# Attention and soft mixture of experts on eight cores: plain 32-bit products for routing and combining, and another order of the start

### What does this kernel compute?

```python
# x (16, 112, 256), ctx (16, 375, 256); 8 heads of 64; E = 16 experts, S = 64 slots each, F = 512
h = layernorm(x)
q, k, v = heads(h @ Wq), heads(ctx @ Wk), heads(ctx @ Wv)      # W: (256, 512)
x = x + merge(softmax(q @ k.T / 8) @ v) @ Wo + bo
y = layernorm(layernorm(x)) * norm_g + norm_b
se = (layernorm(slot_embeds) * slot_g + slot_b) * scale         # (16, 64, 256)
logits = einsum('bnd,esd->bnes', y, se)
dispatch = softmax(logits, axis=1)                              # over the 112 rows
combine = softmax(logits.reshape(16, 112, 1024), axis=-1)       # over all slots
slots = einsum('bnd,bnes->besd', y, dispatch)
gate = gelu(slots @ Wg[e] + bg[e]);  up = slots @ Wu[e] + bu[e]
eout = (gate * up) @ Wd[e] + bd[e]
return x + combine @ eout.reshape(16, 1024, 256)
```

### What was edited?

- Combine weights, expert outputs, bias sums and their biases are no longer split in halves. The weights and outputs are copied once from PSUM (one sequence or half by ScalarE, the other by VectorE), and the combine is one plain 32-bit matmul in place of three fp32r ones.
- The slot embeddings and the transposed routing input are kept whole too, and the routing logits are plain 32-bit products. Their gain and bias are applied by ScalarE for the even quarters and by VectorE for the odd ones. VectorE, not GpSimd, normalises the embeddings, in between the row maxima.
- At the start the context is loaded as 112 and 13 partitions, the key weights as two halves, which VectorE rounds. The first three key tiles are computed pass by pass: upper x upper for all three, then upper x lower of the context, then lower weights. VectorE normalises x. The table of ScalarE is loaded by an early copy. The warm-up matmuls are 9 and 5 ordinary ones in place of 8 and 10 transposes.

```diff
+    with nc.sbuf_tensor("embeddings", [P, DC, EP, 2 * B, S], F32) as se_plain:
+        pass
     sl_hi, sl_lo = halves("slots", [P, DC, EP, 2 * B, S])
 
 
-    with nc.sbuf_tensor("values_1", [P, B * EP * N], F32) as cmb_plain:
-        pass
-    cmb_hi, cmb_lo = halves("combine", [P, B, EP, N])
+    cmb = sb("combine", [P, B * EP * N])
...
-    x2T_hi, x2T_lo = halves("x2T", [P, DC, N])
+    x2T = sb("x2T", [P, DC, N])
...
-    eo_hi, eo_lo = both((kv_hi, kv_lo), 0, 2, B, D)
-    bd_hi, bd_lo = both((kv_hi, kv_lo), IC * MP + 2 * FC * R, D, rows=E)
-    cs_hi, cs_lo = both((kv_hi, kv_lo), IC * MP + 2 * FC * R + D, B, N, rows=E)
+    eo = cols(kv_plain[:, 0, :], 0, 2, B, D)
+    cmbT = cols(cmb, 0, B, EP, N)
+    cs = sb("comb_sums", [E, B, N])
...
-            sp.dma_start(ctx_in[b], ctx[b].rearrange("(p t) d -> p t d", t=MT)).then_inc(s_ctx_in[b], 16)
+            src = ctx[b].rearrange("(p t) d -> p t d", t=MT)
+            for part in (slice(0, MAIN), slice(MAIN, MK)):
+                sp.dma_start(ctx_in[b][part], src[part]).then_inc(s_ctx_in[b], 16)
...
+        def first_keys(tiles):
+
+            dsts = [take_turn("k", 0, i)[:, 0:MP] for i in tiles]
+            pe.wait_ge(s_wk_hi, DC)
+            pe.wait_ge(s_ctxT_hi, DC)
+            for passed in range(3):
+                if passed == 1:
+                    pe.wait_ge(s_ctxT_lo, DC)
+                elif passed == 2:
+                    pe.wait_ge(s_w_lo[WK], 2)
+                for i, dst in zip(tiles, dsts):
+                    for c in range(DC):
+                        weights = w_cols((w_hi, w_hi, w_lo)[passed], WK, c, i * P, P)
+                        keys = (ctxT_hi, ctxT_lo, ctxT_hi)[passed][0][:, c, :]
+                        mm = pe.matmul(dst, weights, keys, start=passed == 0 and c == 0, stop=passed == 2 and c == DC - 1)
+                    if passed == 2:
+                        mm.then_inc(s_made, 1)
...
-            pe.wait_ge(s_x2T_lo, b + 1)
-            pe.wait_ge(s_seT_lo, 2 * half + 2)
-            product(by_expert(bank(LOGIT_BANKS[b][half], N)), [
-                (x2T_hi[:, c, :], x2T_lo[:, c, :], embedding_columns(sl_hi, 2 * half + c),
-                 embedding_columns(sl_lo, 2 * half + c)) for c in range(DC)]).then_inc(s_lg_t, 1)
+            pe.wait_ge(s_x2T_in, b + 1)
+            for c in range(DC):
+                pe.wait_ge(s_seT_by[c], half + 1)
+            for c in range(DC):
+                mm = pe.matmul(by_expert(bank(LOGIT_BANKS[b][half], N)), x2T[:, c, :], embedding_columns(2 * half + c),
+                               start=c == 0, stop=c == DC - 1)
+            mm.then_inc(s_lg_t, 1)
...
-        warm_up(8)
+        warm_up(9)
         transpose_ctx(0)
-        warm_up(10)
-        project_k(0, 0)
-        project_k(0, 1)
+        warm_up(5)
+        first_keys(range(3))
         transpose_x()
-        project_k(0, 2)
         project_k(0, 3)
         transpose_ctx(1)
         project_q(0)
...
-            pe.wait_ge(s_bd_lo, 1)
-            pe.wait_ge(s_cs_lo, 1)
+            pe.wait_ge(s_bd_in, 16)
+            pe.wait_ge(s_cs, 1)
             for b in range(B):
-                product(bank(OUT_BANKS[b], N)[:, 0:D], [(cs_hi[:, b, :], cs_lo[:, b, :], bd_hi, bd_lo)], last=False)
+                pe.matmul(bank(OUT_BANKS[b], N)[:, 0:D], cs[:, b, :], bd_in[:], start=True, stop=False)
 
         def combine(k):
 
-            pe.wait_ge(s_eo_lo, 2 * k + 2)
+            pe.wait_ge(s_eo_act, 2 * k + 2)
+            pe.wait_ge(s_eo_dve, 2 * k + 2)
+            if k == 0:
+                for b in range(B):
+                    for half in range(2):
+                        pe.wait_ge(*moved("c", b, half))
             for b in range(B):
-                product(bank(OUT_BANKS[b], N)[:, 0:D], [
-                    (cmb_hi[:, b, k, :], cmb_lo[:, b, k, :], eo_hi[:, k % 2, b, :], eo_lo[:, k % 2, b, :])],
-                    first=False, last=k == EP - 1).then_inc(s_cb_t, 1)
+                pe.matmul(bank(OUT_BANKS[b], N)[:, 0:D], cmbT[:, b, k, :], eo[:, k % 2, b, :], start=False,
+                          stop=k == EP - 1).then_inc(s_cb_t, 1)
...
-        load_weight(act, WK, Wk)
+        for c in range(DC):
+            act.dma_start(wraw[:, WK, c * INNER:c * INNER + INNER], Wk[c * P:c * P + P, :]).then_inc(s_wk_in[c], 16)
+        act.wait_ge(s_const, 1)
+        copy(early, minus_half[:, 0:1])
...
-        def embeddings_hi(i):
+        def embeddings(i):
 
             act.wait_ge(s_seT, i + 1)
             act.wait_ge(s_se_g, 2)
-            act.activation(embedding_columns(sl_hi, i), by_expert(bank(SE_BANKS[i % 2])), ACT.Identity,
-                           scale=sg_col[:, i % 2:i % 2 + 1], bias=sb_col[:, i % 2:i % 2 + 1]).then_inc(s_seT_hi, 1)
+            act.activation(embedding_columns(i), by_expert(bank(SE_BANKS[i % 2])), ACT.Identity,
+                           scale=sg_col[:, i % 2:i % 2 + 1], bias=sb_col[:, i % 2:i % 2 + 1]).then_inc(s_seT_by[0], 1)
...
-        def x2T_high(b):
+        def x2T_copy(b):
             act.wait_ge(s_x2T_t, b + 1)
-            copy(x2T_hi[:].rearrange("p c n -> p (c n)"), x2T_in(b)).then_inc(s_x2T_hi, 1)
+            need(act, s_lg_t, 2 * b)
+            copy(x2T[:].rearrange("p c n -> p (c n)"), x2T_in(b)).then_inc(s_x2T_in, 1)
...
-        def combine_hi(b, half):
+        def move_combine(b, half):
             act.wait_ge(s_made, turn("c", b, half))
             src = turn_bank("c", b, half)[:, 0:4 * N].rearrange("p (t n) -> p t n", n=N)
-            copy(cmb_hi[:, b, 4 * half:4 * half + 4, :], src).then_inc(s_rounded, 1)
+            copy(cmbT[:, b, 4 * half:4 * half + 4, :], src).then_inc(s_moved_act, 1)
...
-        def output_hi(e):
+        def move_output(e):
             act.wait_ge(s_dn_t, e + 1)
             need(act, s_cb_t, B * (e // 2 - 1))
             if e == 0:
                 act.wait_ge(s_csum, 1)
-            for b in range(B):
-                done = copy(eo_hi[rows_of(e, b), e // 2 % 2, b, :], bank(DOWN_BANK)[rows_of(e, b), 0:D])
-            done.then_inc(s_eo_hi, 1)
+            rows = rows_of(e, 0)
+            copy(eo[rows, e // 2 % 2, 0, :], bank(DOWN_BANK)[rows, 0:D]).then_inc(s_eo_act, 1)
...
         context_hi(0)
-        weight_hi(WK, slice(0, PIECE // 2))
-        weight_hi(WK, slice(PIECE // 2, PIECE))
-        norm_x()
         weight_hi(WQ)
         keys_hi(0, 0)
+        keys_hi(0, 1)
+        x_hi()
+        keys_hi(0, 2)
         weight_hi(WV)
-        x_hi()
-        keys_hi(0, 1)
-        keys_hi(0, 2)
         context_hi(1)
         keys_hi(0, 3)
...
+        def norm_x():
+            dve.wait_ge(s_x_rs, 1)
+            for b in range(B):
+                dve.tensor_scalar(xn[:, b, :], x_in[:, b, :], meanvar[0:N, b, 0:1], rstd[0:N, b:b + 1],
+                                  ALU.subtract, ALU.mult).then_inc(s_xn, 1)
...
-        def weight_lo(w, columns):
-
-            dve.wait_ge(s_w_hi[w], 2)
-            lower(w_lo[:, w, columns], wraw[:, w, columns], w_hi[:, w, columns]).then_inc(s_w_lo[w], 1)
+        def key_weight_columns(c):
+            return slice(c * INNER, c * INNER + INNER)
+
+        def key_weight_hi(c):
+            dve.wait_ge(s_wk_in[c], 16)
+            columns = key_weight_columns(c)
+            dve.tensor_copy(w_hi[:, WK, columns], wraw[:, WK, columns]).then_inc(s_wk_hi, 1)
+
+        def key_weight_lo(c):
+            dve.wait_ge(s_wk_hi, c + 1)
+            columns = key_weight_columns(c)
+            lower(w_lo[:, WK, columns], wraw[:, WK, columns], w_hi[:, WK, columns]).then_inc(s_w_lo[WK], 1)
...
+        def embedding_norm(tiles):
+            dve.wait_ge(s_se_pow, 1)
+            for t in tiles:
+                dve.tensor_scalar(se_in[:, t, :], se_in[:, t, :], se_mv[:, t, 0:1], se_rstd[:, t:t + 1],
+                                  ALU.subtract, ALU.mult).then_inc(s_se_n, 1)
+
+        def embeddings(i):
+
+            dve.wait_ge(s_seT, i + 1)
+            dve.wait_ge(s_se_g, 2)
+            dve.tensor_scalar(embedding_columns(i), by_expert(bank(SE_BANKS[i % 2])), sg_col[:, i % 2:i % 2 + 1],
+                              sb_col[:, i % 2:i % 2 + 1], ALU.mult, ALU.add).then_inc(s_seT_by[1], 1)
...
-        def output_lo(e):
-            dve.wait_ge(s_eo_hi, e + 1)
+        def move_output(e):
+            dve.wait_ge(s_dn_t, e + 1)
+            need(dve, s_cb_t, B * (e // 2 - 1))
             if e == 0:
-                dve.wait_ge(s_csum, B)
-            for b in range(B):
-                at = rows_of(e, b), e // 2 % 2, b
-                done = lower(eo_lo[at], bank(DOWN_BANK)[rows_of(e, b), 0:D], eo_hi[at])
-            done.then_inc(s_eo_lo, 1)
-
-
+                dve.wait_ge(s_csum, 1)
+            rows = rows_of(e, 1)
+            dve.tensor_copy(eo[rows, e // 2 % 2, 1, :], bank(DOWN_BANK)[rows, 0:D]).then_inc(s_eo_dve, 1)
...
+        key_weight_hi(0)
         statistics_x()
+        key_weight_hi(1)
+        variance_x()
         context_lo(0)
```

(124 more changed lines are left out.)

44 lines of the change are left out of this document (9 added, 35 removed).

### What did one profiled run look like?

One profiled execution on the slowest core, in us unless ns is written; L12 is line 12 of the kernel. 1 busy time (PEld: TensorE's weight loads), 2 busy tenths in 40 slices (PEclk: granted clock), 3 DMA queues, 4 the chain that ended last, 5 costly groups with the idle time before them and its releaser, 6 DMA issues.

```text
span 197.0 us, 3697 instructions; the slowest of 8 cores (192.9 to 197.0 us)
## 1 busy us (share of the span) xinstructions
PE 166.4 (84%) x1016; PEld 139.4 (71%) x1016; DVE 132.2 (67%) x222; ACT 126.5 (64%) x247; POOL 107.6 (55%) x106
## 2 busy tenths in 40 slices
PE   3069589997875995989699999999999999999941
PEld 3159567876665963656478888898888889898831
DVE  0063287756679254787967999968979888895433
ACT  0087324888681054669977898948898788886230
POOL 5057568999997227355505066661656666566000
PEclk9999999999997599699999999999999999999997
DMA  5359889001800399312320638889689988600001
GB/s 100 131 165 242 139 180 303 9 0 15 308 0 3 108 295 342 107 37 75 106 106 4 210 109 298 245 245 316 223 285 309 296 256 285 242 0 5 0 0 47
DMA packets 21543, 30.27 MB, mean 154 GB/s; under 512 B 1722, under 2 KB 12250, under 8 KB 21524
## 3 DMA queue, kind: packets, MB, share of 16 engines
q1 hardware_dynamic: 21252, 29.51, 49.1%
q10 hardware_dynamic: 272, 0.52, 1.1%
HBM read 29.80 MB, written 0.23 MB: 152 GB/s over the span
## 4 chain that ended last, share of the span: by engine, by line
PE 55%; POOL 12%; DMA 10%; DVE 8%; issue 8%; ACT 3%; SPq 2%; DVEq 1%; ACTq 0%; POOLq 0%
PE banks L399 13%; PE banks L401 13%; PE banks L400 13%; DMA weights_raw<-in_L_ffn_slot_embeds 6%; DMA shared<-in_ctx 4%; POOL weights_raw L1403 4%; PE banks L669 4%; PE banks L657 4%; POOL weights_raw L1414 3%; PE banks L514 2%; PE banks L500 2%; POOL weights_lo L1374 2%; PE banks L525 2%; DVE slots_lo L994 2%; POOL slots_lo L1408 2%
## 5 line engine op out<-in xcount | busy, mean ns | idle before, releaser
L1374 POOL TENSOR_TENSOR weights_lo<-weights_raw,weights_hi 128x512 fp32r<-128x512 f32 x44 | 65.1, 1500 | 55.6 <-ACT weights_hi L737 55.6
L737 ACT ACTIVATE weights_hi<-weights_raw 128x1024 fp32r<-128x1024 f32 (+1 forms) x52 | 52.5, 1038 | 2.3 <-PE banks L525 1.9
L994 DVE TENSOR_TENSOR keys_values_lo<-banks,keys_values_hi 64x256 fp32r<-64x256 f32 (+4 forms) x61 | 31.4, 524 | 23.6 <-ACT keys_values_hi L737 22.7
L737 ACT ACTIVATE keys_values_hi<-banks 64x256 fp32r<-64x256 f32 (+4 forms) x61 | 27.4, 462 | 25.0 <-PE banks L401 18.8
L994 DVE TENSOR_TENSOR weights_lo<-weights_raw,weights_hi 128x1024 fp32r<-128x1024 f32 (+1 forms) x27 | 36.1, 1336 | 1.7 <-ACT weights_hi L737 1.7
L400 PE MATMUL banks<-weights_lo,slots_hi 128*128 128x512 f32 x64 | 25.2, 393 | 0.0
L401 PE MATMUL banks<-weights_hi,slots_lo 128*128 128x512 f32 x64 | 25.1, 393 | 0.0
L399 PE MATMUL banks<-weights_hi,slots_hi 128*128 128x512 f32 x64 | 25.1, 392 | 0.0
L399 PE MATMUL banks<-weights_hi,keys_values_hi 128*128 128x256 f32 x64 | 18.2, 284 | 1.7 <-DVE keys_values_lo L994 1.7
L401 PE MATMUL banks<-weights_hi,keys_values_lo 128*128 128x256 f32 x64 | 18.0, 281 | 0.0
L400 PE MATMUL banks<-weights_lo,keys_values_hi 128*128 128x256 f32 x64 | 17.9, 280 | 0.0
(11 more groups left out here) (169 smaller groups left out, 362.0 us busy)
## 6 DMA issues: line engine op xcount, KB each, us to landing
weights_raw<-in_L_ffn_Wg SPq DMA_DIRECT2D x16, 512.0 KB, 6.4
weights_raw<-in_L_ffn_Wu SPq DMA_DIRECT2D x16, 512.0 KB, 7.2
weights_raw<-in_L_ffn_Wd SPq DMA_DIRECT2D x16, 512.0 KB, 5.9
weights_raw<-in_L_ffn_slot_embeds SPq DMA_DIRECT2D x1, 1024.0 KB, 12.1
weights_raw<-in_L_xattn_Wk ACTq DMA_DIRECT2D x1, 512.0 KB, 7.9
weights_raw<-in_L_xattn_Wq SPq DMA_DIRECT2D x1, 512.0 KB, 5.5
weights_raw<-in_L_xattn_Wv SPq DMA_DIRECT2D x1, 512.0 KB, 6.8
weights_whole<-in_L_xattn_Wo SPq DMA_DIRECT2D x1, 512.0 KB, 9.2
```

Of the source, the lines that this page charges most:

```text
L737: return act.activation(dst, src, ACT.Copy, **kw)
L994: return dve.tensor_tensor(dst, src, raw(hi), ALU.subtract)
L1374: done = pool.tensor_tensor(w_lo[:, at, part], wraw[:, at, part], raw(w_hi[:, at, part]), ALU.subtract)
```

### How fast was the old version?

| | |
|---|---|
| median of 3 runs | 198.5 us (198.43 to 198.57) |
| the profiled execution | 198.78 us, span 197.0 us on the slowest core |
| busy in the span | PE 84%, PE weight loads 71%, VectorE 67%, ScalarE 64%, GpSimd 55% |
| mean granted TensorE clock by core | 0.962 to 0.980 |
| chain that ended last | PE 55%, GpSimd 12%, DMA 10%, VectorE 8%, issue 8%, ScalarE 3% |

### What did the forecast say?

It took TensorE's waits at the start, GpSimd's chain in attention and gapless TensorE among the experts as deciding, plus the end's output move: 198.5 - 2.5 - 2.5 + 1 - 2 = 192.5 us, range 189 to 196.5 us.

### Did it help?

New time over old: 0.9522, so faster.

The changed kernel took 189.31 us (median of 10 runs, 188.4 to 191.45), beside 198.77 us for the kernel before in the same series: ratio 0.9522, 95% interval 0.9491 to 0.9553, which is 9.5 us less. The forecast was 192.5 us, with a range of 189 to 196.5 us: the time lies 0.3 us above its lower end. Executions in which one die of the chip ran at a lower granted clock count in the medians but not in the ratios.

What follows compares the result with a forecast made beforehand.

Steps and rivals of the forecast that it cites:

- 2.5 us at the start: Start, where TensorE waits for context and key weights: split load and upper halves first, counted as 2.5 us less.
- 2.5 us in attention: Attention stretch, GpSimd as the chain: only TensorE's waits come back and VectorE gets eight more operations, 2.5 us less.
- 2 us at the end: End: parallel output copies save 1.4 us, and some 0.6 us of the same for the expert before, 2 us less.
- 1 us in the experts: Expert stretch, TensorE without gaps: plain products at 0.43 against 0.38 us, 16 combines and bias sums, about 1 us more.
- two loads of GpSimd together: Attention: 9.65 us of normalising embeddings goes to VectorE, 3.74 us of three embedding remainders disappears; inside attention's 2.5 us.
- later steps would wait for the second context: Start: waits for second context and embeddings hold part of the gain back, so 2.5 us was counted.
- all 16 and the bias sums: Expert stretch: the plain products counted there, 16 combines with the bias sums, adding about 1 us.
- the prediction had 0.5 us: End: output move of 1.87 us over two engines in turn, with parallel copies leaving about 0.5 us.
- Routing: nothing, as forecast: Routing logits as one plain product: one move less, TensorE time somewhat more, together nothing.

### Why the direction was right and the gain half as large again as forecast

The forecast was a gain of 6.0 us: 2.5 us at the start, 2.5 us in attention and 2 us at the end, less 1 us in the experts. The medians of the stretches give 4.5, 4.6 and 1.6 us, less 0.5 us; the time fell by 9.5 us. So the direction and the signs of the four terms came as forecast, and the sum fell short because both large terms were too small, which left the time just inside the range.

**The main cause of the gain.** The lower halves of the slot embeddings went. Keeping embeddings and routing input whole, this part of the change alone in the kernel before, took it from 198.9 to 194.0 us (ratio 0.9773, 4.5 us of the 9.5 us). That run also halves the scaling operations and makes the routing products plain, and doesn't separate the three; the waits below are those for the lower halves and what stood behind them. The new start is nearly as large a cause, 4.5 us at the first scores. GpSimd had spent 3.74 us on three of the embeddings' lower halves and 1.29 us on the fourth, in the middle of attention. VectorE waited 2.35 us for one of them, and TensorE for VectorE. GpSimd's next work then stood beside two instructions of VectorE, which took 4.23 us; with the lower halves gone they took 1.85 us. TensorE's waits in this stretch fell from 5.2 to 2.1 us. From the first to the last group of transposed probabilities the kernel needed 17.0 us before, 13.8 us with this part alone and 13.6 us in the whole change.

**Embeddings: the right engine, the wrong half of its work.** The prediction put down 2.5 us to two loads of GpSimd together, the 9.65 us of normalising the embeddings and the 3.74 us of their lower halves. With the normalisation back on GpSimd the changed kernel took 189.75 us, ratio 0.9522, the same as without (some 1.2 us either way): that work was covered by TensorE's keys and values. In the kernel before it cost TensorE no wait either: from its first scores to 47.6 us the slowest core shows none of over 0.15 us. The chain of waits had named GpSimd there, but moving that work off it gave nothing. The 5 us that stood after the probabilities were the ones that counted.

**Attention: 2.5 us was too small.** In the traces it is 3.4 us up to the last group of transposes, and 1.4 us more (6.9 to 5.5 us in the median) up to the routing input, for which the prediction had no term; the stretch ahead of both grew by 0.2 us. The latter goes with TensorE's clock, as the cores of one kernel show. In the kernel before one core kept the full clock there: its 48 matmuls of attended values took 2.52 us and the stretch 5.2 us. The seven others fell to half of it after TensorE's wait of 2.02 us: 2.86 to 4.75 us for the 48 matmuls, 5.5 to 7.4 us for the stretch.

```profile
61.95 2.52 PE L514 MATMUL banks<-weights_whole,values 125*64 125x112 f32 x48 [1.23 <-DVE weights_whole L1085]
```

In the changed kernel, where that wait is 0.63 to 0.67 us, six cores kept the full clock (2.52 and 5.5 us) and two fell (3.90 and 4.03 us, 6.9 and 7.0 us). On the slowest core the mean granted clock from 60 to 70 us was 0.66 before and 1.00 after. A wait of 1.53 us for VectorE's copies of the transposed probabilities stands ahead of these matmuls now; it was 1.23 us on the core above. The prediction had the clock in no term. No run changed it by itself, so its share of the whole gain stays open.

**The start: 2.5 us was too small.** The first scores start 4.5 us earlier in the median (29.2 to 24.7 us). The prediction held part of that back because later steps would wait for the second context. They don't: the same split brings that context too, 21.05 us before and 16.3 us after in the median, and no core of the changed kernel waits longer than 0.69 us ahead of it (2.16 us on the slowest core before). With the loads in one piece again the changed kernel took 193.3 us, 4.2 us more. With the split alone the kernel before took 196.2 us, 2.6 us less; its keys still waited 2.11 us for the lower half of the key weights. With the first key tiles in turn in place of by passes the changed kernel took 191.8 us, 2.9 us more. The start's parts need one another, and their prices don't add: 4.2 and 2.9 us undone singly, against 4.5 us at the first scores for all of it.

One term of the start was in no sum and no run. In the kernel before, ScalarE loaded its table for 1.28 us when it was about to copy the transposed context; in the changed kernel an early copy has it load before any data is there:

```profile
10.33 1.28 ACT L737 ACT_TABLE_LOAD   x1 [10.33 <-PE banks L431]
...
2.04 1.28 ACT L759 ACT_TABLE_LOAD   x1 [2.04 <-POOL minus_rest L1352]
```

The first line is of the kernel before. By these rows up to 1.3 us of the start can be this, an estimate. It was not tested, and neither were the other warm-up matmuls.

The context's 125 partitions were the slow shape. Cut into 112 and 13, the first context was transposed 1.6 us earlier in the kernel before (9.05 to 7.5 us) and 1.9 us in the new start (8.5 to 6.6 us), the second 1.2 and 3.1 us. The rows before don't show this by themselves: the 375 KB of the context took 8.18 us, but the 512 KB of key weights, issued beside it from 128 partitions, took 7.9 us too, and the 512 KB of query weights behind them 5.5 us. The Trainium skill, "DMA: Bandwidth & Descriptors", in the section on why a DMA increments its semaphore by 16, says that the number of DMA engines is the largest up to 16 that divides the outermost sizes; by that rule 125 partitions use 5, 112 use 16 and 13 use 13. The measured times agree in direction; no row of these runs tells the engines of one transfer.

**Experts: sign right, size half.** One more microsecond for the plain products was forecast; the stretch grew from 81.7 to 82.2 us. With the three passes back it is 81.7 us, 0.57 us less before rounding. Twelve of the 16 combines stand in this stretch, the others in the last one. They cost 0.57/12 = 0.05 us each, which is what the forecast's rows gave; what was too large was counting all 16 and the bias sums, which added nothing that shows.

**The end: about right.** 2 us was forecast, 1.6 us came (7.6 to 6.0 us). With three passes back it is 7.8 us. From the first move of the last output to the last combine 0.64 us pass, where it was 1.87 us; the prediction had 0.5 us. TensorE's wait ahead of the last down projection fell from 1.70 to 1.04 us. In both kernels it is for the lower half of the hidden rows, for which each engine first moved two halves of an output before and moves one now.

**Routing: nothing, as forecast.** From the routing input to the first expert's hidden transposes both kernels took 35.6 us. TensorE's four products of routing logits became plain ones, and the lower halves of the routing input fell away.

### What carries over to other kernels?

An engine that the chain names for 10 us need not be worth 10 us, or any: ask of each of its operations whether the waiting engine has work of its own until then, and put the single operation back to find out. A transfer's outermost size is worth a look before its bytes, and an earlier load may be worth more when the work behind it is shortened too (4.2 against 2.6 us here). A wait of TensorE may cost twice, once by itself and once by a lower clock behind it: after the wait of 2.02 us seven of eight cores fell to it, after that of 0.63 us two. Before splitting an operand in three cheap passes, count the remainders' engine time and waits with TensorE's: here a plain product that was 0.05 us dearer saved one copy after another at the end.

### What did the runs show of the hardware that was not expected?

VectorE and GpSimd stretched each other, either way round. The lower half of the key weights, 128x512 from two SBUF operands, took VectorE 1.34 us before, where it began 0.48 us after GpSimd's like instruction. In the changed kernel it began together with it and took 1.81 to 1.83 us on seven cores and 4.12 us on the slowest one. By that core's timeline:

```profile
10.44 4.12 DVE L1000 TENSOR_TENSOR weights_lo<-weights_raw,weights_hi 128x512 fp32r<-128x512 f32 x1
...
10.43 1.29 POOL L1376 TENSOR_TENSOR weights_lo<-weights_raw,weights_hi 128x512 fp32r<-128x512 f32 x1
...
11.67 2.34 POOL L1381 TENSOR_TENSOR weights_lo<-weights_raw,weights_hi 128x1024 fp32r<-128x1024 f32 x1
```

and on core 1 of the same execution:

```profile
9.95 1.29 POOL L1376 TENSOR_TENSOR weights_lo<-weights_raw,weights_hi 128x512 fp32r<-128x512 f32 x1
9.96 1.83 DVE L1000 TENSOR_TENSOR weights_lo<-weights_raw,weights_hi 128x512 fp32r<-128x512 f32 x1
...
11.20 2.82 POOL L1381 TENSOR_TENSOR weights_lo<-weights_raw,weights_hi 128x1024 fp32r<-128x1024 f32 x1
```

Both start together, and on both cores GpSimd's second instruction comes right behind its first. VectorE ends 0.55 us after an instruction of GpSimd: on core 1 after the first (11.24 to 11.79 us), and GpSimd's second one took 2.82 instead of 2.34 us; on the slowest core only after the second (14.01 to 14.56 us). In the kernel before it is 0.55 us after GpSimd's one instruction too (14.41 to 14.96 us). What decides who goes first is not shown: the long case came on one of the 40 cores in the five traces with the new start, and on the others VectorE took 1.79 to 1.83 us. This fits what the Trainium skill, "SBUF — State Buffer", section "Who interferes with whom", says of a VectorE instruction with two SBUF inputs: its second input comes through a read port shared with GpSimd, which is locked for a whole instruction, so that the other waits. The TensorE wait of 2.77 us for these weights is the changed kernel's longest, on its slowest core, and not its order of passes but this collision made it long: core 1 waited 0.47 us. The granted clock was 0.50 from 14.6 us on behind this wait, and this core's first scores start at 26.8 us, against 24.7 us in the median.

The granted clock in these traces is either 1.00 or 0.50, 2.4 or 1.2 GHz. The time at the lower one, worked out as 2 x (1 - mean granted clock) x span, was 7.7 to 14.7 us per core before, 1.9 to 6.4 us with whole embeddings alone and 0 to 4.9 us in the changed kernel.
